# Reordering silus, query statistics and context loads at the turn of two token groups

## The diff under test

- ScalarE: the fourth group's query statistics are cut in two, sums and squares. They ran ahead of the silu of unit 0; now the sums follow that silu, the squares the silu of unit 1, and coefficients and the first query come behind the squares.
- ScalarE: the first group's rows are rescaled in step (2, 1) rather than (1, 5).
- GpSimd: both low parts of the first group's tokens stand ahead of the products of step (1, 4); the power of the fourth group's query variance is taken behind the products of step (1, 7), no longer those of (1, 6).
- Sync engine: the last group's context rows are loaded ahead of the zeros for the three sum buffers and the weights of five experts.

```diff
+            more_ctx(3)
             for a in accs:
...
             for e in range(NPRE):
                 weights(e)
-            more_ctx(3)
...
+                    if t == 0 and p == 4:
+                        xn_low(t, 0)
+                        xn_low(t, 1)
                     if p < 4:
                         products(g, p + 4)
                     elif g + 1 < G:
                         products(g + 1, p - 4)
+                    if p == 7 and g + 2 < G:
+                        query_pow(g + 2)
                     if p == 1:
                         token_pow(t)
-                    if p == 6 and g + 2 < G:
-                        query_pow(g + 2)
-                    if p in (4, 5):
+                    if t and p in (4, 5):
                         xn_low(t, p - 4)
...
-            def q_stats(g):
+            def q_sums(g):
                 act_e.wait_ge(x_sem[g], 16)
                 act_e.wait_ge(s["rq_ready"], g)
                 act_e.wait_ge(s["q_tr"], GB * g)
...
                 own(ins)
                 own(act_e.activation(nmq[:], qsum[:], ACT.Copy, scale=-1.0 / L))
+
+            def q_squares(g):
                 for b in range(GB):
...
-            q_stats(2)
+            q_sums(2)
+            q_squares(2)
...
-                    if p == 7 and g + 2 < G:
-                        q_coef(g + 2)
-                        query(g + 2, 0)
...
                     if p == 5:
                         token_coef(t)
-                        base_rows(t)
-                        if g + 2 < G:
-                            q_stats(g + 2)
+                        if t:
+                            base_rows(t)
+                    if g == 1 and p == 6:
+                        q_sums(g + 2)
+                    if g == 1 and p == 7:
+                        q_squares(g + 2)
+                        q_coef(g + 2)
+                        query(g + 2, 0)
+                    if g == 2 and p == 1:
+                        base_rows(0)
```

## The computation

```python
def _L0_xattn_ref(k, v, q, ssm_kernel, D, head_dim):
    ...
    kv = jnp.einsum('bhil,bhjl->bijhl', k_, v_)
    ...
    y = jnp.fft.irfft(kv_f * kernel_f, n=fft_size)[..., :L]
    out = y + kv * D[None, None, None, :, None]
    out = jnp.einsum('bijhl,bhil->bjhl', out, q_)
    ...
def _L0_ffn_ref(hidden_states, w_norm, w_router, ...):
    ...
    x = (w_norm * (xf * jax.lax.rsqrt(var + EPS))).astype(inp.dtype)
    ...
    probs = jax.nn.softmax(logits.astype(jnp.float32), axis=-1)
    w_topk, sel = jax.lax.top_k(probs, K)
    ...
    g = jnp.einsum('ech,ehf->ecf', buf, w_gate)
    u = jnp.einsum('ech,ehf->ecf', buf, w_up)
    y = jnp.einsum('ecf,efh->ech', jax.nn.silu(g) * u, w_down)
    ...
    sh = jax.nn.silu(x @ sw_gate) * (x @ sw_up) @ sw_down
    sh = jax.nn.sigmoid(x @ w_shared_gate) * sh
    return inp + out.reshape(Bq, Sq, Hq)
x = x + jnp.tanh(g_xattn[0]) * _L0_xattn_ref(ctx_2048, ctx_2048, _layernorm(x, axis=-1), L0_xattn_ssm_kernel, L0_xattn_D, 8)
x = x + jnp.tanh(g_ffn[0]) * _L0_ffn_ref(_layernorm(x, axis=-1), L0_ffn_w_norm, L0_ffn_w_router, ...)
```

## The kernel as it stood

| what | value |
|---|---|
| median of 3 runs | 321.08 us (318.03 to 321.09) |
| profiled execution, time | 319.66 us |
| its span | 317.9 us |
| PE busy | 275.6 us (87%) |
| DVE busy | 204.1 us (64%) |
| POOL busy | 192.0 us (60%) |
| ACT busy | 122.7 us (39%) |
| mean granted TensorE clock | 0.964 |

### Its profile

One profiled execution on the slowest core, in us unless ns is written; L12 is line 12 of the kernel. 1 busy time (PEld: TensorE's weight loads), 2 busy tenths in 40 slices (PEclk: granted clock), 3 DMA queues, 4 the chain that ended last, 5 costly groups with the idle time before them and its releaser, 6 DMA issues.

```text
span 317.9 us, 4992 instructions
## 1 busy us (share of the span) xinstructions
PE 275.6 (87%) x1482; PEld 224.8 (71%) x1482; DVE 204.1 (64%) x586; ACT 122.7 (39%) x342; POOL 192.0 (60%) x265
## 2 busy tenths in 40 slices
PE   2978659947998989899699999899999999999980
PEld 1877549835887868798477777677777777778750
DVE  2679999747769998688953621134554445555695
ACT  2248436871365701349115920143334333321100
POOL 2898977535689867686377677107655666652200
PEclk9979997968999999999979999999999999999996
DMA  6899999998112112011059930409999999668798
GB/s 203 246 301 292 302 269 386 384 299 234 56 42 72 61 53 74 37 65 45 4 174 284 236 102 0 132 20 241 252 260 259 256 290 295 104 114 234 165 354 306
DMA packets 53322, 59.65 MB, mean 188 GB/s; under 512 B 6744, under 2 KB 48920, under 8 KB 53296
## 3 DMA queue, kind: packets, MB, share of 16 engines
q1 hardware_dynamic: 42336, 47.24, 48.9%
q0 software_dynamic: 7680, 8.95, 14.3%
q10 hardware_dynamic: 3280, 3.15, 2.9%
HBM read 36.83 MB, written 27.21 MB: 201 GB/s over the span
## 4 chain that ended last, share of the span: by engine, by line
PE 42%; DVE 18%; SPq 15%; DMA 12%; ACT 6%; issue 5%; POOL 1%; DVEq 0%; ACTq 0%; POOLq 0%
PE Y L1220 12%; DMA arena<-in_ctx_dram 5%; SPq L300 5%; PE pg L1065 5%; DVE arena L788 4%; PE pd L1239 4%; DMA expert_sum<-arena,ide 4%; PE Y L1239 4%; SPq L290 4%; SPq L296 3%; PE pu L1065 3%; DVE x_sb L989 3%; PE Y L1211 2%; PE pm L1230 2%; PE pg L1098 2%
## 5 line engine op out<-in xcount | busy, mean ns | idle before, releaser
L396 POOL DMA_INDIRECT dispatched<-rows,dsu x64 | 63.4, 990 | 31.5 <-issue 23.9
L470 POOL DMA_INDIRECT expert_sum<-arena,ide x32 | 49.6, 1550 | 46.8 <-DVE arena L979 39.2
L788 DVE TENSOR_REDUCE arena<-arena 128x128 f32<-128x1024 f32 x32 | 38.7, 1212 | 0.2
L1053 PE MATMUL Y<-arena 128*128 128x144 f32 x128 | 28.3, 304 | 11.5 <-DVE arena L780 11.0
L966 DVE TENSOR_TENSOR arena<-arena,Y 128x176 f32<-128x176 f32 x32 | 10.8, 338 | 37.6 <-ACT arena L688 37.6
L798 DVE TENSOR_TENSOR act<-silu,pu 128x512 f32<-128x512 f32 x20 | 13.7, 686 | 31.5 <-PE pu L1065 17.5
L1053 PEld LDWEIGHTS Y<-arena 128*128 128x128 f32 x128 | 20.8, 196 | 15.8 <-issue 12.3
L681 ACT ACTIVATE arena<-Y,wn 128x128 f32<-128x128 f32 x64 | 20.0, 364 | 29.6 <-PE Y L1211 29.5
L547 ACT ACTIVATE silu<-pg 128x512 f32<-128x512 f32 x20 | 11.9, 595 | 48.9 <-PE pg L1065 48.8
L1055 PE MATMUL Y<-arena 128*128 128x144 f32 x128 | 26.7, 291 | 0.0
L1054 PE MATMUL Y<-arena 128*128 128x144 f32 x128 | 26.7, 291 | 0.0
(11 more groups left out here) (180 smaller groups left out, 653.3 us busy)
## 6 DMA issues: line engine op xcount, KB each, us to landing
expert_sum<-zrow SPq DMA_DIRECT2D x3, 2176.0 KB, 17.5
dispatched<-zrow SPq DMA_DIRECT2D x1, 4624.0 KB, 21.1
arena<-dispatched SPq DMA_DIRECT2D x32, 144.5 KB, 4.1
arena<-expert_sum SPq DMA_DIRECT2D x16, 256.0 KB, 5.8
arena<-in_L_ffn_w_gate_dram SPq DMA_DIRECT2D x18, 176.0 KB, 3.7
arena<-in_L_ffn_w_up_dram SPq DMA_DIRECT2D x18, 176.0 KB, 4.7
arena<-in_L_ffn_w_down_dram SPq DMA_DIRECT2D x18, 176.0 KB
first_slots<-in_L_ffn_w_gate_dram SPq DMA_DIRECT2D x14, 176.0 KB, 4.0
```

The costliest lines, as they stand in the source:

```text
L396: pool.indirect_dma_start(buf, bass.IndirectOffsetOnAxis(ap=dsu[:, t % 2, j:j + 1], axis=0), rows[:, t % 2, j // K, :], None, bounds_check ...
L470: pool.indirect_dma_start(accs[a], bass.IndirectOffsetOnAxis(ap=ide[:, e % NO:e % NO + 1], axis=0), ye[:, e % NO, :], None, compute_op=ALU ...
L788: dve.tensor_reduce(oT[:, g % 2, :, 2 * HD * p:2 * HD * (p + 1)].rearrange("l e (a j) -> l a e j", a=2), Z[:, p % 2].rearrange("l (a e) j ...
L1053: pe.matmul(yv[:, 0], TT[:, h, P:L], kvv[:, 0], start=True, stop=True)
```

## Timing with the edit

Faster: a run takes 2.9% less time than it did.

The changed kernel takes 311.0 us (median of 4 runs, 310.34 to 311.31), the kernel before 320.66 us beside it (4 runs, 318.03 to 321.09). The ratio is 0.9713, with a 95% interval of 0.9656 to 0.9769: faster by 2.3 to 3.4%. The profiled execution took 310.34 us with a span of 308.6 us, 9.3 us less than before.

What follows compares the result with a forecast made beforehand. VectorE was taken to set the pace around the turn from second to third token group, stopping twice; 7.5 us gained there, less 0.5 us for GpSimd, gave 321.1 - 7 = 314 us, range 310 to 317.5.

Steps and rivals of the forecast that it cites:

- The silu of unit 0: First VectorE stop, 5.98 us: silu would end near 62, letting VectorE use unit 0 at about 62.5 instead of 68.29: 5.8 us.
- Unit 2 and the sum of 7.5 us: Both VectorE stops at the turn to the third token group: use of unit 2 at 74.0 instead of 81.56, 7.5 us in all.
- What ends the second stop: VectorE's 3.78 us wait until 81.56: the fourth group's first query, estimated at 71.0, would now end it; context there by then.
- The moved rescaling costs nothing: ScalarE: the first group's rescaling needs 2.08 us and fits in a ScalarE gap of 2.7 us.
- The 0.5 us taken off for GpSimd: After the turn: 0.5 us deducted from the gain, as GpSimd gains only some 5 us.
- The low parts are off the path: GpSimd's moved low parts of the first group's tokens were put off the path, with no gain or cost.
- Zeros and weights against dispatches: First sixteen dispatches, 990 ns each, might grow by half beside later loads: about 322 us; slower by over 1%: chance 0.03.

## Afterwards

### Why the prediction was right, and where it missed

**The main cause.** Two waits stood in series at the turn from the second to the third token group, and only removing both pays in full. ScalarE did the first group's rescaling and the fourth group's statistics ahead of a silu that TensorE and VectorE needed, that of unit 0, the first piece of the shared expert (units 1 and 2 follow); behind that, TensorE needed a context tile whose load was queued behind zeros and weights. With both removed the time fell from 320.66 to 311.0 us (ratio 0.9713). With ScalarE's order alone put back the ratio was 0.9924, about a quarter of the gain; with the loads alone put back it was 1.0064, a loss. The parts don't add up, as an early silu only makes TensorE wait for the tile sooner: 8.15 us instead of 1.72.

**TensorE's clock: little of the gain.** In the kernel before, TensorE made unit 1 at a granted clock of 0.50 (68.31 to 73.20 us) behind its wait of 4.18 us for the silu. The unit's twelve products took 5.22 us, and 2.87 us in the changed kernel. But VectorE had waited only 0.31 us for that unit, so little of this stood on the path.

**The silu of unit 0: right.** The forecast had VectorE's use of unit 0 at 62.5 us instead of 68.29. It came at 61.49 us in an execution that was already 0.86 us ahead before anything of the turn, so at 62.35 us with that head start added back. TensorE's up product ended the wait, as foreseen.

**Unit 2 and the sum of 7.5 us: right in size, in part by luck.** The forecast for VectorE's use of unit 2 was 74.0 us instead of 81.56; measured were 73.19 us, or 74.05 with the 0.86 us added. The turn gave 8.37 - 0.86 = 7.51 us. The near match hides two errors that cancel. The transpose of the fourth group's first query was forecast for 71.1 us and came at 69.90, or 70.76 with the 0.86 us, so 0.34 us early; from there to the use of unit 2 the forecast allowed 2.9 us and it took 3.29 (in the kernel before, from 78.32 to 81.56 us, it was 3.24).

**What ends the second stop: half right.** The forecast named the fourth group's first query. TensorE did wait for it, but only 0.56 us. Of VectorE's 2.61 us most is TensorE's own work, which could not begin before VectorE's reduction: transposes from 68.47, gate and up products from 70.09 to 73.1 us. The context tile was there, as forecast.

**"The moved rescaling costs nothing": right.** It ran from 77.36 to 79.42 us, and ScalarE's next instruction, at 80.16 us, waited for TensorE. With the rescaling alone put back ahead of the silu, unit 0 was used 1.91 us later and unit 2 1.12 us later, counted from the reduction behind the router; the kernel took 312.32 us.

**The 0.5 us taken off for GpSimd: wrong.** GpSimd's first dispatch moved from 74.37 to 68.43 us, 5.9 us, and less than VectorE's 7.2 us by then. But GpSimd had idle time to catch up with: its power for the second group's norm began at 87.76 us before, behind 2.60 us of waiting for VectorE, and begins at 79.39 us now, behind 0.19 us, which is 8.37 us sooner. VectorE's lead stayed the same from unit 2 (8.37 us) to its last reduction at 149.05 us (8.38 us). Nothing had to be taken off.

**"The low parts are off the path": not quite.** VectorE's copy of the top scores took 1.17 us before and 0.33 us after. Before, it ended at 58.07 us, when GpSimd's subtraction of a low part ended (58.03); the change moved that subtraction away. TensorE's convolution behind unit 0 came 62.50 - 61.22 = 1.28 us earlier, 0.42 us beyond the 0.86 us, so at most about 0.4 us of the 7.51 us came from there, and the forecast had put it at nothing. Whether any did is not shown: with that subtraction alone put back, that convolution came 8.26 us behind the reduction ahead of the router, sooner than the changed kernel's 8.67 us, and the kernel took 311.41 us, too near 311.0 to tell.

**Zeros and weights against dispatches: didn't happen.** The forecast's way to a loss was that the dispatches would grow beside the later loads. They took 990 ns each before and after.

**The rest of the difference.** The medians differ by 9.7 us, the profiled spans by 9.3, and the forecast was 7. Besides the 7.51 us of the turn, the spans hold 0.86 us from before the router of the first token group. Its greater part, 0.71 us, is there at the second reduction, which runs at 21.86 us in the kernel before and between 20.56 and 21.15 in five others, of the changed kernel and of those with one part put back, that share all instructions up to there; so we take it for scatter, in which that one execution came last. The last 0.9 us come after the fourth group. VectorE's lead is 8.89 us by 174.51 us of the kernel before; it first grew at the last transposes, whose granted clock was 0.52 (158.7 to 160.5 us) and is now 0.75 (150.33 to 151.6 us), behind the same wait of 2.57 and 2.56 us. In the final additions it reaches 9.31 us. A longer series of the kernel before, 19 runs, has a median of 319.15 us and reaches from 315.96 to 322.43, so the 320.66 us beside the changed kernel lie 1.5 us above it, and some of the 9.7 us may be scatter too. The mis-sized term of the forecast is thus the 0.5 us for GpSimd; the other 2.2 us between 7 and 9.7 come from outside the turn, about which the forecast said nothing.

### What to carry to other kernels

Where an engine stops twice on one path, take the two waits together: find for each what ends it, and then ask what the second would be if the first were gone. Here the early silu, with the loads late, left the kernel slower than before (1.0064). In an engine's own order, and in a load queue, what others wait for goes ahead of long work that no one needs soon.

### What the runs showed of the hardware

A wait of TensorE can cost beyond its end. After 8.15 us of idleness, with the context loads put back, it made unit 2 at a mean granted clock of 0.61 in the stretch from 77.0 to 82.5 us. That mean holds both of its levels: 0.50, which is 1.2 of 2.4 GHz, from 77.72 to 81.28 us, where the products came 0.43 us apart, and 1.00 from 81.53 us on, where they came 0.23 us apart. In the changed kernel, where it paused 1.36 and 0.56 us, the same products ran at 1.00. Two waits for the silu of unit 0 show the same: behind 4.18 us in the kernel before the clock was 0.50 (68.31 to 73.20 us), and behind 4.60 us with ScalarE's order put back 0.61 (66.90 to 71.30 us). The Trainium skill, page "TensorE: Matmul & The Clock Gate", section "What's actually happening", says that the clock is set by how busy the array has been recently; the trace agrees for these long waits (0.50 to 0.61 against 1.00).

A short pause is no safeguard. With the second low part of the first group put back, TensorE paused 1.36 and 0.56 us as in the changed kernel, and yet the clock was 0.50 from 69.6 to 72.5 us and the use of unit 2 came 1.6 us later after that of unit 0. What set the clock there the runs don't show.

A small copy of VectorE can wait inside its own record for GpSimd: 128x16 elements took 0.18 to 1.17 us at the first group's router (0.18 with the rescaling put back, 1.17 in the kernel before), and in the kernel before, in the changed one and in that with the second low part put back it ended 0.03 to 0.04 us after an instruction of GpSimd. The second group shows it again in the changed kernel, first DVE, then POOL, ending at 94.58 and 94.54 us:

```profile
92.84 1.74 DVE L869 COPY top<-mx 128x16 f32<-128x16 f32 x1
```

```profile
92.68 0.63 POOL L384 TENSOR_TENSOR arena<-arena 128x256 f32<-128x256 f32 x1
93.28 1.26 POOL L407 TENSOR_TENSOR xnT_low<-xnT,xnT_high 128x512 fp32r<-128x512 f32 x1
```

The Trainium skill, page "SBUF — State Buffer", section "Who interferes with whom", says that such a copy can use a port pair that VectorE shares with GpSimd, and that the later of the two is then held back until the other is done. The trace agrees as to the end of the copy (1.74 us here, 0.33 us at 56.03 us). The copy of 92.84 us began behind the first of the two GpSimd instructions shown and ahead of the second, and it outlasted both.
